# A graph-attention kernel: weights and scans of a window kept in PSUM, and both sums of a step made ahead of the query products

## The chip, the cores and the metric

The kernel runs on one core of one Trainium2 chip. The metric is the device time of one execution in microseconds (us), lower is better. Work is spread over TensorE (PE, with its weight loads PEld), VectorE (DVE), ScalarE (ACT), GpSimd (POOL, which here only issues gathers) and SyncE (SP, which only issues transfers).

## What is computed

Three layers of typed graph attention over 6250 nodes and 100000 edges sorted by destination, then a linear attention over the same nodes and an eight-expert feed-forward net. The change touches only the attention over the edges:

```
scores = jnp.sum(q_dst * kt, axis=-1) / scale
scores = scores * mu[l].T[edge_type]
m = jax.ops.segment_max(scores, dst, num_segments=N)
e = jnp.exp(scores - m[dst])
s = jax.ops.segment_sum(e, dst, num_segments=N)
w = e / (s[dst] + 1e-10)
agg = jax.ops.segment_sum(V[src] * w[..., None], dst, num_segments=N)
```

There are 8 heads of 32 values; keys and values of an edge are one gathered row of 512 words. All data are float32.

## The kernel before, in words

**Visits and steps.** Edges come in 784 tiles of 128. A tile that crosses a block of 128 destination nodes is visited once for each block, which makes 832 visits. `build_edges` (line 649 on) works in steps of four visits (NQ = 208 steps a layer, called n below), and every four steps form a window of 16 visits (VK = 52 windows a layer, called c). With three layers there are 156 windows.

**What a step does.** POOL issues four indirect DMAs (L733) into one of ten ring slots of `ring`. PE makes the query products (`expand`, L818): one-hot matrices times the table of queries, four products of 256 columns in two halves. DVE multiplies them with the gathered keys (`multiply`, L903) and sums by head (`reduce`, L909). Seven steps later (LAG = 7, `old = n - 7`) DVE multiplies the value rows by the edge weights (`weigh`, L916) and PE sums them by node (`gather_up`, two sums a step: L832 one visit, L835 clears a bank, L836 the other visit). ACT copies one bank out (`carry`, L770) and DVE adds the other (`add`, L926). ACT also builds the one-hot matrices (L744, L750, L757, L765).

**What a window does.** The softmax maximum runs as a chain of small steps through bank MISC of PSUM: PE turns the scores (`turn_scores`, L843), DVE scans them forward and back (`scan_tiles` L943, `scan_back` L948) and spreads the ends (`spread_ends`, L956), PE brings them to 8 heads (`to_heads`, L849), DVE chains visits (`chain`, L967 to L970), PE brings the result back (`to_visits`, L856), DVE masks and reduces it (`mask_heads` L976, `enter_visits` L982) and joins it to the scans (`join` L988, `join_back` L993), then `measure_gap` L1005. PE turns the maximum (`turn_most`, L863), DVE subtracts (`subtract`, L998), ACT takes the exponent straight into the ring (`exponents`, L780), and `weigh` reads it there. For the sums that go on across windows, DVE makes `diag` (L1012), PE multiplies it (`spread_gap`, L867), ACT makes the factor (`fade`, L789) and DVE rescales a row of sums (`rescale`, L934, L936).

**Order.** Every engine runs a list written out by hand in a loop over n. A step's place in its window is called `at` (DVE: n modulo 4). PE's step begins with `gather_up`, which waits for the semaphores `weighed` and `picked`; DVE's step ends with `weigh`. So PE's step n+1 begins when DVE has ended its step n. Before, DVE does the scans at 0, chain to `measure_gap` at 1, subtract and diag at 2, rescale at 3. PE's small steps before stand at the end of its step, except `to_visits`, which follows the first sum.

Of the kernel before, what the change touches and what calls it, by code (L numbers as in the profile page):

```python
# [645 lines left out]
def build_edges(nc, k, w, layer, dram):  # L646
# [12 lines left out]
    both, most = a.take([2 * P]), a.take([P])  # L659
    less = both[:, 0:P]  # L660
# [3 lines left out]
    gap, diag, decay = a.take([1]), a.take([H]), a.take([H])  # L664

    turned_at, ends_at, heads_at, most_at, factor_at = 0, P, P + 32, P + 64, 2 * P + 64
# [10 lines left out]
    def loaded(engine, n, places):  # L677
# [5 lines left out]
        "turned scanned spread chain_in chained handed masked entered joined most most_t less weights " \  # L683
        "gap diag spread_gap decay rescaled " + \
        " ".join([f"kv{j}" for j in range(RING)] + [f"cols{j}" for j in range(4)] + [f"window{j}" for j in range(3)])
    with stage(nc, "edges", names, True) as (block, s):
# [52 lines left out]
        def _(act):  # L739
# [33 lines left out]
            def exponents(c):  # L773
                act.wait_ge(s["less"], c + 1)
                first = 4 * c % RING
# [7 lines left out]
                ins.then_inc(s["weights"], 1)  # L783

            def fade(c):
                act.wait_ge(s["spread_gap"], c)
                if c >= 2:
                    act.wait_ge(s["rescaled"], c - 1)
                act.activation(decay, k.psum[:, MISC, factor_at:factor_at + H], ACT.Exp, scale=-1.0).then_inc(s["decay"], 1)  # L789
# [21 lines left out]
        def _(pe):  # L811
# [10 lines left out]
            def gather_up(p, bank):  # L822
# [3 lines left out]
                if pair == 0:  # L826
                    pe.wait_ge(s["picked"], n + 1)
                    pe.wait_ge(s["weighed"], n + 1)
                if p >= 2:
                    pe.wait_ge(s["added"], p - 1)  # L830
# [41 lines left out]
            for n in range(-1, NQ + LAG):  # L872
                old = n - LAG
                c, at = divmod(n - 3, 4)
# [19 lines left out]
                if has and at == 3 and c:  # L894
                    spread_gap(c)

        @block.vector
        def _(dve):
# [30 lines left out]
            def rescale(c, block):  # L929
# [4 lines left out]
                dve.tensor_tensor(row, row, along(decay, 2, HD), ALU.mult)  # L934
                row = k.sums[:, ds(block, 1), D:RW].rearrange("p a h -> p (a h)")
                dve.tensor_tensor(row, row, decay, ALU.mult).then_inc(s["rescaled"], 1)  # L936

            def scan_tiles(c):
                dve.wait_ge(s["turned"], c + 1)
                dve.wait_ge(s_window[c % 3], 32 * (c // 3 + 1))  # L940
                if c:
                    dve.wait_ge(s["weights"], c)
                dve.tensor_tensor_scan(both[:, 0:P], masks[c % 3][:, 0, :], k.psum[:, MISC, turned_at:turned_at + P], -BIG,  # L943
                                       ALU.add, ALU.max).then_inc(s["scanned"], 1)

            def scan_back(c):
                dve.wait_ge(s["scanned"], 2 * c + 1)
                dve.tensor_tensor_scan(both[:, P:2 * P][:, ::-1],  # L948
                                       masks[c % 3].rearrange("p a s -> p (a s)")[:, 1:P + 1][:, ::-1],
                                       both[:, 0:P][:, ::-1], -BIG, ALU.add, ALU.max).then_inc(s["scanned"], 1)  # L950

            def spread_ends(c):
# [3 lines left out]
                dve.scalar_tensor_tensor(ends, along(both[:, P - 1:P + 1], 2, SC), -1.0e9, along(k.own[:, :], 1, 2),  # L956
# [27 lines left out]
            def join(c):  # L984
                dve.wait_ge(s["entered"], c + 1)
                if c:
                    dve.wait_ge(s["most_t"], c)
                dve.scalar_tensor_tensor(most, masks[c % 3][:, 1, :], enter[:, 0:1], both[:, P:2 * P],  # L988
                                         ALU.add, ALU.max).then_inc(s["joined"], 1)

            def join_back(c):
                dve.wait_ge(s["joined"], c + 1)
                dve.scalar_tensor_tensor(most, masks[c % 3][:, 2, :], enter[:, 1:2], most,  # L993
# [26 lines left out]
            for n in range(NQ + LAG):  # L1020
# [6 lines left out]
                if has and at == 1:  # L1027
                    chain(c)
# [861 lines left out]
```

## Time and profile before

| what | value |
|---|---|
| median of 3 runs | 7189.68 us (7187.45 to 7192.55) |
| the profiled execution's own time | 7182.54 us |
| its span in the trace | 7181.0 us |
| mean granted TensorE clock | 0.956 of full |
| busy share PE, DVE, ACT, POOL over the span | 86%, 67%, 49%, 42% |

The page cuts the span into 40 slices. The stage of the edges is where POOL's digit is 7 (three times seven slices, once a layer). There DVE's digit is 8 or 9, PE's is 8 or 9, and POOL's is 7. The rest of the span is not touched by the change. Durations are of single instructions; in the timeline a matmul of float32 is two records, and consecutive records of one engine overlap by a little, so distances between starts are what adds up.

### The profile page before, as it was taken

What the parts mean: (1) busy time and instruction counts of PE and PEld (TensorE: products, weight loads), DVE (VectorE), ACT (ScalarE), POOL (GpSimd) and SP (SyncE); (2) the same over time, 40 slices, a digit from 0 to 9 for tenths busy, and PEclk for the clock granted to TensorE, in tenths of its full rate; (3) what the DMA queues carried; (4) which work ended last, traced back from release to release, by engine and by line L of the source; (5) the groups of instructions that cost most, each with busy time, mean ns of one, the idle gap of its engine ahead of it and who ended that gap; (6) DMA issues with size and microseconds to landing.
All of it is one profiled execution on the core that took longest, in us unless ns stands there. A gap on an engine that the chain in (4) does not pass through costs nothing. (4 is left out here: it accounts for less than half of the span.)

```text
span 7181.0 us, 97031 instructions
## 1 busy us (share of the span) xinstructions
PE 6204.1 (86%) x25396; PEld 4188.4 (58%) x25396; DVE 4778.0 (67%) x9039; ACT 3499.2 (49%) x7980; POOL 3013.3 (42%) x3027
## 2 busy tenths in 40 slices
PE   0888998989978899988997889999989756999999
PEld 0855555556676555555666655655556423666666
DVE  4588998965556899987454688999845584232223
ACT  0567777742245777775223577777622211222223
POOL 1177777730015777775001477777700131000000
PEclk9999999989988999998998999999999997999999
DMA  5777777730057777774003877777600201000000
GB/s 147 257 241 216 219 218 217 220 93 32 29 194 253 215 220 222 220 216 144 29 29 122 277 212 217 221 220 222 199 24 32 70 26 24 23 23 23 23 23 18
DMA packets 603202, 1010.75 MB, mean 141 GB/s; under 512 B 113687, under 2 KB 436723, under 8 KB 602835
## 3 DMA queue, kind: packets, MB, share of 16 engines
q0 software_dynamic: 207120, 674.60, 30.9%
q1 hardware_dynamic: 379107, 318.02, 14.9%
q10 hardware_dynamic: 16608, 13.97, 0.6%
q8 instruction: 141, 2.31, 0.1%
q14 instruction: 226, 1.85, 0.1%
HBM read 847.70 MB, written 158.62 MB: 140 GB/s over the span
## 5 line engine op out<-in xcount | busy, mean ns | idle before, releaser
L733 POOL DMA_INDIRECT arena<-scratch_rows,idx_key x2496 | 2680.0, 1074 | 829.7 <-issue 750.9
L818 PE MATMUL psum<-table,arena 128*128 x4992 | 1357.3, 397 | 81.0 <-ACT arena L750 63.5
L818 PEld LDWEIGHTS psum<-table,arena 128*128 128x128 f32 x4992 | 970.9, 198 | 246.1 <-issue 91.2
L832 PE MATMUL psum<-arena 128*128 128x264 f32 x2496 | 840.7, 420 | 266.3 <-issue 249.5
L381 POOL TENSOR_TENSOR arena<-arena 128x4 f32<-128x4 f32 x117 | 24.0, 205 | 2355.8 <-DVE arena L353 2355.8
L903 DVE TENSOR_TENSOR arena<-psum,arena 128x1024 f32<-128x1024 f32 x624 | 756.1, 1212 | 290.2 <-DMA arena<-scratch_rows,idx_key 260.9
L770 ACT COPY table<-psum 128x264 f32 x1248 | 464.4, 372 | 949.9 <-PE psum L836 948.8
L836 PE MATMUL psum<-arena 128*128 128x264 f32 x2496 | 921.2, 452 | 0.0
L757 ACT ACTIVATE arena<-iota_row,keycol 128x128 bf16<-128x128 f32 x2496 | 794.8, 392 | 0.0
L916 DVE TENSOR_TENSOR arena<-arena 128x1024 f32<-128x1024 f32 x624 | 756.9, 1213 | 0.3
L909 DVE TENSOR_REDUCE arena<-arena 128x32 f32<-128x1024 f32 x624 | 752.3, 1206 | 0.5
L1641 PE MATMUL psum<-arena 128*128 128x512 f32 (+1 forms) x1664 | 697.1, 570 | 1.1 <-ACT arena L1134 1.1
L1724 ACT ACTIVATE arena<-psum,arena 128x512 f32<-128x512 f32 (+1 forms) x416 | 291.5, 751 | 803.5 <-PE psum L1641 803.0
L832 PEld LDWEIGHTS psum<-arena 128*128 128x128 f32 x2496 | 441.2, 197 | 412.3 <-issue 352.8
L926 DVE SCALAR_TENSOR_TENSOR table<-table,started,psum 128x264 f32 x1248 | 599.4, 480 | 82.2 <-PE psum L836 54.4
L1832 DVE SCALAR_TENSOR_TENSOR table<-psum,arena,table 128x256 f32<-128x256 f32 x416 | 172.5, 477 | 601.9 <-PE psum L1709 601.8
L1269 PE MATMUL psum<-arena,tail 128*128 128x512 f32 (+1 forms) x1248 | 529.7, 577 | 43.1 <-ACT arena L1134 43.0
L1285 PE MATMUL psum<-tail,arena 128*128 128x256 f32 x2352 | 514.6, 379 | 1.4 <-ACT arena L1314 1.4
L1641 PEld LDWEIGHTS psum<-arena 128*128 128x128 f32 x1664 | 307.3, 191 | 325.6 <-issue 318.1
L744 ACT ACTIVATE arena<-arena,minus_col 128x512 bf16<-128x512 bf16 x624 | 450.2, 721 | 86.1 <-DMA arena<-scratch_keyrow 86.1
L1134 ACT COPY arena<-psum 128x1024 f32<-128x1024 f32 x104 | 105.2, 1011 | 777.7 <-PE psum L1123 777.7
L1285 PEld LDWEIGHTS psum<-tail,arena 128*128 128x128 f32 x2352 | 446.4, 190 | 63.3 <-ACT arena L1314 2.9
(208 smaller groups left out, 8223.2 us busy)
## 6 DMA issues: line engine op xcount, KB each, us to landing
scratch_rows<-arena SPq DMA_DIRECT2D x294, 384.0 KB, 3.0
arena<-scratch_keyrow SPq DMA_DIRECT2D x624, 128.0 KB, 4.1
arena<-scratch_rows,idx_key POOLq DMA_INDIRECT x2496, 4.2
arena<-scratch_state SPq DMA_DIRECT2D x52, 512.0 KB, 3.8
scratch_state<-arena SPq DMA_DIRECT2D x39, 512.0 KB, 2.9
arena<-scratch_state POOLq DMA_DIRECT2D x147, 128.0 KB, 3.2
arena<-scratch_masks SPq DMA_DIRECT2D x156, 96.0 KB
arena<-in_x SPq DMA_DIRECT2D x1, 6656.0 KB, 21.6
```

Of the source, the lines that this page charges most:

```text
L733: pool.indirect_dma_start(out=slots(n)[:, q, 0:KV], out_offset=None, in_=dram.rows, in_offset=bass.IndirectOffsetOnAxis(ap=k.idx_key[:, m: ...
L757: ins = act.activation(apart[:, q, :], k.iota_row[:, :], ACT.Abs, scale=-1.0, bias=k.keycol[:, 4 * n + q:4 * n + q + 1])
L818: t = pe.matmul(k.psum[:, 2 * (n % 2) + q // 2, (q % 2) * D:(q % 2 + 1) * D], pick_t[n % 2][:, q, :], k.queries[:, ds(blocks[q], 1), :].re ...
L832: pe.matmul(k.psum[:, A_BANK + pair, 0:RW], pick[n % 2][:, 2 * pair, :], rows[:, 0], start=True, stop=True)
L836: pe.matmul(k.psum[:, ds(bank, 1), 0:RW].rearrange("p a n -> p (a n)"), pick[n % 2][:, 2 * pair + 1, :], rows[:, 1], start=False, stop=Tru ...
L903: dve.tensor_tensor(keys(n), k.psum[:, b:b + 2, :].rearrange("p b (q d) -> p (b q) d", d=D), keys(n), ALU.mult).then_inc(s["multiplied"], 1)
L909: dve.tensor_reduce(scores[n // 4 % 2][:, at:at + 4 * H].rearrange("p (q h) -> p q h", h=H), keys(n).rearrange("p q (h d) -> p q h d", h=H ...
L916: dve.tensor_tensor(rows, rows, along(slots(n)[:, :, KV:KV + H], 3, HD), ALU.mult).then_inc(s["weighed"], 1)
L926: dve.scalar_tensor_tensor(row, row, k.started[:, p:p + 1], k.psum[:, A_BANK + p % 2, 0:RW], ALU.mult, ALU.add).then_inc(s["added"], 1)
L1269: t = pe.matmul(k.psum[:, 6 + j % 2, 0:nodes], w1[:, f, j * P:(j + 1) * P], unitT[:, f, 0:nodes], start=(f == 0), stop=(f == 1))
L1285: t = pe.matmul(two_banks(k, 4)[:, q, :], hidden[:, j, q * P:(q + 1) * P], w2[:, j, :], start=(j == 0), stop=(j == J - 1))
L1641: t = pe.matmul(k.psum[:, bank + f2, 0:nodes], wts[:, 2 * e + f, f2 * P:(f2 + 1) * P], of[:, f, 0:nodes], start=(f == 0), stop=(f == 1))
```

## The change

It moves three things into PSUM's bank MISC: the edge weights that `weigh` reads (ACT writes them to PSUM first, and still writes them to the ring for the sums), both scans with the joined maximum, and the factor of `rescale`. Waits are added, which keep two engines from working in that bank at once: `fade` waits for `weighed`, `spread_gap` waits for `weights`, the window's first `weigh` waits for `spread_gap`, and `gather_up` of a window's first step waits for a new semaphore `written`. PE now makes both sums first, then the query products, and the small PE steps stand between the two sums (`turn_scores`, `to_heads`, `turn_most`) or between the two halves of the query products (`to_visits`, `spread_gap`). DVE's small steps now come behind `multiply`.

The core of the diff:

```
+    turned_at, most_at, weights_at, ends_at, heads_at, factor_at, decay_at = 0, P, 2 * P, 3 * P, 3 * P + 32, 3 * P + 64, 3 * P + 72
...
             def exponents(c):
                 act.wait_ge(s["less"], c + 1)
+                act.activation(misc(weights_at, P), less, ACT.Exp, scale=-1.0).then_inc(s["weights"], 1)
...
-                ins.then_inc(s["weights"], 1)
+                ins.then_inc(s["written"], 1)
...
             def fade(c):
                 act.wait_ge(s["spread_gap"], c)
+                act.wait_ge(s["weighed"], 4 * c + 1)
...
             def spread_gap(c):
                 pe.wait_ge(s["diag"], c)
+                pe.wait_ge(s["weights"], c + 1)
...
-                c, at = divmod(n - 3, 4)
+                c, at = divmod(n - 4, 4)
                 has = 0 <= c < VK
                 if old >= 0:
                     gather_up(2 * old, row[4])
-                if has and at == 2:
-                    to_visits(c)
-                if n + 1 < NQ:
-                    expand(n + 1, row, 0)
-                if old >= 0:
-                    gather_up(2 * old + 1, row[5])
-                if n + 1 < NQ:
-                    expand(n + 1, row, 1)
-                if n + 2 < ROWS:
-                    row = loaded(mybir.EngineType.PE, n + 2, slice(0, 6))
                 if has and at == 0:
                     turn_scores(c)
                 if has and at == 1:
                     to_heads(c)
                 if has and at == 2:
                     turn_most(c)
-                if has and at == 3 and c:
+                if old >= 0:
+                    gather_up(2 * old + 1, row[5])
+                if n + 1 < NQ:
+                    expand(n + 1, row, 0)
+                if has and at == 1:
+                    to_visits(c)
+                if has and at == 2 and c:
                     spread_gap(c)
+                if n + 1 < NQ:
+                    expand(n + 1, row, 1)
...
             def weigh(n):
-                if n % 4 == 0:
-                    dve.wait_ge(s["weights"], n // 4 + 1)
+                c, at = divmod(n, 4)
+                if at == 0:
+                    dve.wait_ge(s["weights"], c + 1)
+                    if c:
+                        dve.wait_ge(s["spread_gap"], c)
                 rows = slots(n)[:, :, D:KV].rearrange("p q (h d) -> p q h d", h=H)
-                dve.tensor_tensor(rows, rows, along(slots(n)[:, :, KV:KV + H], 3, HD), ALU.mult).then_inc(s["weighed"], 1)
+                by = misc(weights_at + 4 * at * H, 4 * H).rearrange("p (q h) -> p q h", h=H)
+                dve.tensor_tensor(rows, along(by, 3, HD), rows, ALU.mult).then_inc(s["weighed"], 1)
...
-                if has and at == 1:
-                    chain(c)
-                if has and at == 2:
-                    subtract(c)
                 if n < NQ:
                     multiply(n)
...
                 if has and at == 1:
-                    mask_heads(c)
-                if has and at == 2 and c:
-                    make_diag(c)
+                    chain(c)
+                if has and at == 2:
+                    subtract(c)
...
-                if has and at == 1:
-                    enter_visits(c)
+                if has and at == 2 and c:
+                    make_diag(c)
...
                 if has and at == 1:
+                    mask_heads(c)
+                    enter_visits(c)
                     join(c)
                     join_back(c)
                     measure_gap(c)
```

The change moves instructions at three places that the prediction speaks of. In the rows below `edges_x` is the semaphore x; ISA rows set an address; 8x32 is `to_heads`, 128x32 is `to_visits`.

PE, the step of the window in which `to_heads` and `to_visits` lie, before:

```order
L849 MATMUL psum<-arena,sel 8x32 [waits edges_chained,edges_spread]
L832 MATMUL psum<-arena 128x264 [waits edges_added,edges_weighed,edges_picked]
L835 MATMUL psum<-zeros 128x264 [waits edges_carried]
L836 ISA
L836 MATMUL psum<-arena 128x264
L856 MATMUL psum<-arena,sel_back 128x32 [waits edges_masked,edges_chained]
L818 ISA [waits edges_multiplied,edges_pick_t]
L818 MATMUL psum<-table,arena 128x256
```

Before, `to_heads` comes ahead of the step's first sum and `to_visits` right behind it (L856), ahead of all query products.

PE, the same step in the changed kernel:

```order
L842 MATMUL psum<-arena 128x264
L855 MATMUL psum<-arena,sel 8x32 [waits edges_chained,edges_spread]
L838 MATMUL psum<-arena 128x264 [waits edges_added]
L841 MATMUL psum<-zeros 128x264 [waits edges_carried]
L842 ISA
L842 MATMUL psum<-arena 128x264
L822 ISA [waits edges_multiplied,edges_pick_t]
L822 MATMUL psum<-table,arena 128x256
L822 ISA
L822 MATMUL psum<-table,arena 128x256
L862 MATMUL psum<-arena,sel_back 128x32 [waits edges_masked,edges_chained]
L822 ISA
```

Now `to_heads` (L855) lies between the sums, and `to_visits` (L862) comes behind both sums and half of the query products; the other half follows it.

DVE, the next step (place 2 of the window), from the multiply to the window's first weigh, in the changed kernel:

```order
L910 TENSOR_TENSOR arena<-psum,arena 128x4x256 [waits edges_kv8,edges_expanded]
L680 TENSOR_LOAD visit_row
L1009 SCALAR_TENSOR_TENSOR arena<-psum,arena 128x128 [waits edges_written,edges_most_t]
L937 ISA [waits edges_added,edges_carried,edges_summed]
L937 SCALAR_TENSOR_TENSOR table<-table,started,psum 128x264
L1023 TENSOR_SCALAR arena<-ident,arena 8x8 [waits edges_spread_gap,edges_gap]
L916 TENSOR_REDUCE arena<-arena 128x32 [waits edges_multiplied]
L927 TENSOR_TENSOR arena<-psum,arena 128x4x256 [waits edges_spread_gap,edges_weights]
```

The subtraction (L1009) moved from ahead of the multiply to behind it, and the weigh (L927) now waits for `spread_gap` too, which PE makes behind both sums and half of its query products.

## Rows read from the trace of the kernel before

**Rows 1.** The page: the span.
```profile
span 7181.0 us, 97031 instructions
```

**Rows 2.** One stretch inside the first layer's edges (us, busy of each engine, PEclk, DMA).
```profile
409.00:1490.00 1081.00, 978.36 (x3910) 638.72 (x3909) 978.27 (x1711) 778.96 (x1868) 842.50 (x779) 0.97 0.73 218
```

**Rows 3.** Groups by line, 400 to 1300 us: count, busy us, mean ns, idle before and releasers.
```profile
L733 POOL DMA_INDIRECT arena<-scratch_rows,idx_key x647 | 701.8, 1085 | 200.2 <-issue 195.0 <-PE psum L836 5.2
...
L916 DVE TENSOR_TENSOR arena<-arena 128x1024 f32<-128x1024 f32 x163 | 197.7, 1213 | 0.0
...
L903 DVE TENSOR_TENSOR arena<-psum,arena 128x1024 f32<-128x1024 f32 x162 | 196.3, 1212 | 58.6 <-DMA arena<-scratch_rows,idx_key 58.2
```

**Rows 4.** Timeline of POOL: start us, length us, operation.
```profile
608.15 1.84 POOL L733 DMA_INDIRECT arena<-scratch_rows,idx_key  x1 [0.30 <-issue]
...
616.27 0.94 POOL L733 DMA_INDIRECT arena<-scratch_rows,idx_key  x1 [0.30 <-issue]
```

**Rows 5.** Timeline of DVE, place 1 of a window and the beginning of place 2.
```profile
607.96 1.22 DVE L916 TENSOR_TENSOR arena<-arena 128x1024 f32<-128x1024 f32 x1
609.09 0.48 DVE L926 SCALAR_TENSOR_TENSOR table<-table,started,psum 128x264 f32 x1
...
609.79 1.19 DVE L903 TENSOR_TENSOR arena<-psum,arena 128x1024 f32<-128x1024 f32 x1
611.19 0.19 DVE L976 TENSOR_TENSOR arena<-own,psum 128x32 f32<-128x32 f32 x1 [0.21 <-PE psum L856]
...
611.81 0.18 DVE L982 TENSOR_REDUCE arena<-arena 128x2 f32<-128x32 f32 x1
611.91 1.21 DVE L909 TENSOR_REDUCE arena<-arena 128x32 f32<-128x1024 f32 x1
613.03 0.34 DVE L988 SCALAR_TENSOR_TENSOR arena<-arena 128x128 f32<-128x128 bf16 x1
...
613.93 1.21 DVE L916 TENSOR_TENSOR arena<-arena 128x1024 f32<-128x1024 f32 x1
...
615.47 0.27 DVE L998 SCALAR_TENSOR_TENSOR arena<-psum,arena 128x128 f32<-128x128 f32 x1
...
617.34 0.21 DVE L1012 TENSOR_SCALAR arena<-ident,arena 8x8 f32<-8x8 f32 x1
```

**Rows 6.** Timeline of PE, the same windows.
```profile
605.61 0.61 PE L832 MATMUL psum<-arena 128*128 128x264 f32 x2
...
606.37 0.71 PE L836 MATMUL psum<-arena 128*128 128x264 f32 x2
606.92 1.03 PE L818 MATMUL psum<-table,arena 128*128 x4
608.10 0.23 PE L849 MATMUL psum<-arena,sel 128*8 128x32 f32 x2 [0.15 <-DVE arena L956]
...
610.11 0.71 PE L836 MATMUL psum<-arena 128*128 128x264 f32 x2
610.75 0.40 PE L856 MATMUL psum<-arena,sel_back 8*128 8x32 f32 x2
...
614.21 0.27 PE L863 MATMUL psum<-ident,arena 128*128 128x128 f32 x1
...
619.74 0.38 PE L867 MATMUL psum<-arena 8*128 8x8 f32 x2
```

**Rows 7.** Timeline of ACT: the copy behind a first sum.
```profile
610.95 0.38 ACT L770 COPY table<-psum 128x264 f32 x1 [1.96 <-PE psum L836]
```

**Rows 8.** Two stretches of 3.4 us: ahead of a fall of the clock, and after it.
```profile
718.50:721.90 3.40, 1.46 (x8) 0.60 (x6) 3.40 (x9) 1.53 (x3) 2.78 (x3) 0.98 0.80 237
721.90:725.30 3.40, 3.40 (x9) 2.18 (x9) 2.29 (x5) 1.77 (x6) 2.50 (x3) 0.50 0.80 228
```

**Rows 9.** Timeline of DVE at the lower clock, the wait for `to_visits`.
```profile
723.96 0.19 DVE L976 TENSOR_TENSOR arena<-own,psum 128x32 f32<-128x32 f32 x1 [1.09 <-PE psum L856]
```

More of the change, by code:

```diff
@@ L658, in build_edges @@
     scores = [a.take([P]) for _ in range(2)]
-    both, most = a.take([2 * P]), a.take([P])
-    less = both[:, 0:P]
+    less, most = a.take([P]), a.take([P])
     ends, heads, enter = a.take([2, SC]), a.take([2, SC]), a.take([2])
@@ L663, in build_edges, with misc @@
     later = [x.rearrange("p a v -> p (a v)")[:, SC + 1:2 * SC + 2] for x in hand]
-    gap, diag, decay = a.take([1]), a.take([H]), a.take([H])
-    turned_at, ends_at, heads_at, most_at, factor_at = 0, P, P + 32, P + 64, 2 * P + 64
+    gap, diag = a.take([1]), a.take([H])
+    turned_at, most_at, weights_at, ends_at, heads_at, factor_at, decay_at = 0, P, 2 * P, 3 * P, 3 * P + 32, 3 * P + 64, 3 * P + 72
+    def misc(at, count, parts=P):
+        return k.psum[0:parts, MISC, at:at + count]
     def slots(n):
@@ L682, in build_edges @@
     names = "away apart pick_t expanded multiplied reduced weighed picked summed added carried cleared weights_in " \
-        "turned scanned spread chain_in chained handed masked entered joined most most_t less weights " \
+        "turned scanned spread chain_in chained handed masked entered joined most most_t less weights written " \
         "gap diag spread_gap decay rescaled " + \
@@ L828, in gather_up @@
                     pe.wait_ge(s["weighed"], n + 1)
+                    if n % 4 == 0:
+                        pe.wait_ge(s["written"], n // 4 + 1)
                 if p >= 2:
@@ L940, in scan_tiles @@
                 dve.wait_ge(s_window[c % 3], 32 * (c // 3 + 1))
-                if c:
-                    dve.wait_ge(s["weights"], c)
-                dve.tensor_tensor_scan(both[:, 0:P], masks[c % 3][:, 0, :], k.psum[:, MISC, turned_at:turned_at + P], -BIG,
+                dve.tensor_tensor_scan(misc(turned_at, P), masks[c % 3][:, 0, :], misc(turned_at, P), -BIG,
                                        ALU.add, ALU.max).then_inc(s["scanned"], 1)
@@ L947, in scan_back @@
                 dve.wait_ge(s["scanned"], 2 * c + 1)
-                dve.tensor_tensor_scan(both[:, P:2 * P][:, ::-1],
+                dve.tensor_tensor_scan(misc(most_at, P)[:, ::-1],
                                        masks[c % 3].rearrange("p a s -> p (a s)")[:, 1:P + 1][:, ::-1],
-                                       both[:, 0:P][:, ::-1], -BIG, ALU.add, ALU.max).then_inc(s["scanned"], 1)
+                                       misc(turned_at, P)[:, ::-1], -BIG, ALU.add, ALU.max).then_inc(s["scanned"], 1)
             def spread_ends(c):
@@ L955, in spread_ends @@
                     dve.wait_ge(s["chain_in"], c)
-                dve.scalar_tensor_tensor(ends, along(both[:, P - 1:P + 1], 2, SC), -1.0e9, along(k.own[:, :], 1, 2),
+                dve.scalar_tensor_tensor(ends, along(misc(most_at - 1, 2), 2, SC), -1.0e9, along(k.own[:, :], 1, 2),
                                          ALU.max, ALU.mult).then_inc(s["spread"], 1)
@@ L985, in join @@
                 dve.wait_ge(s["entered"], c + 1)
-                if c:
-                    dve.wait_ge(s["most_t"], c)
-                dve.scalar_tensor_tensor(most, masks[c % 3][:, 1, :], enter[:, 0:1], both[:, P:2 * P],
+                dve.scalar_tensor_tensor(misc(most_at, P), masks[c % 3][:, 1, :], enter[:, 0:1], misc(most_at, P),
                                          ALU.add, ALU.max).then_inc(s["joined"], 1)
@@ L992, in join_back @@
                 dve.wait_ge(s["joined"], c + 1)
-                dve.scalar_tensor_tensor(most, masks[c % 3][:, 2, :], enter[:, 1:2], most,
+                if c:
+                    dve.wait_ge(s["most_t"], c)
+                dve.scalar_tensor_tensor(most, masks[c % 3][:, 2, :], enter[:, 1:2], misc(most_at, P),
                                          ALU.add, ALU.max).then_inc(s["most"], 1)
@@ L997, in subtract @@
                 dve.wait_ge(s["most_t"], c + 1)
-                dve.scalar_tensor_tensor(less, k.psum[:, MISC, most_at:most_at + P], -1.0e9, scores[c % 2],
+                if c:
+                    dve.wait_ge(s["written"], c)
+                dve.scalar_tensor_tensor(less, misc(most_at, P), -1.0e9, scores[c % 2],
                                          ALU.max, ALU.subtract).then_inc(s["less"], 1)
```

8 lines of the change are left out of this document (5 added, 3 removed).

## The prediction

> **What bounds the kernel now.** I read the page first: the profiled execution has a span of 7181.0 us [rows 1] and took 7182.54 us itself, 0.1% under the median of 7189.68; a change is summed against 7182.5 and the 7 us are put back at the end. Only the stage of the edges changes, and there the windows show nothing idle at first sight: in 1081 us PE and DVE are both busy for 978 us and POOL for 843 [rows 2]. So I went to the groups by line. POOL's gathers took 1085 ns each, 647 of them 701.8 us, and the idle time ahead of them is 200.2 us, of which 195.0 is its own issue [rows 3]: together 902 us of 900. POOL never rests; it is the bound. In the same 900 us there are 162 multiplies [rows 3], so a step takes 900 / 162.5 = 5.54 us and a window of four steps 22.15 us. DVE is the one that waits for POOL: 58.2 us ahead of L903 for gathered rows [rows 3], 58.2 / 40.6 windows = 1.43 us a window. Without that wait a window would be 22.15 - 1.43 = 20.72 us; this is what DVE needs as the steps are ordered now.
>
> Why POOL needs 1085 ns shows in its timeline. The issue that starts at 616.27 took 0.94 us, the one at 608.15 took 1.84 [rows 4]. The second starts under L916, the `weigh` that reads two SBUF operands, from 607.96 to 609.18 [rows 5], and ends 0.81 us after it. The first starts under an L903, which reads one operand from PSUM. So issues under `weigh` are held until it ends.
>
> **The change part by part.**
>
> (1) `weigh` reads its factor from PSUM. It becomes an operation like L903, and POOL's issues go at 0.94 + 0.30 us each [rows 4]: 16 in a window are 19.9 us, against 22.15 now. Alone this would leave DVE as the bound at 20.72.
>
> `weigh` itself does not get dearer or cheaper: with one PSUM operand the 128x1024 operation took 1212 ns, with none 1213 [rows 3]. I cost all operands that move to PSUM at nothing. The Trainium skill (VectorE: DVE Perf Modes, the section on the TRN2 errata) gives a PSUM source a fixed part of 120 cycles against 58 for SBUF at 0.96 GHz, 65 ns more an instruction; by that rule, as an estimate, some ten operations of a window would add 0.65 us and the total would be 100 us higher. The trace does not agree for this form, and the rows decide.
>
> (2) ACT has one more exponent a window (128x128 to PSUM) and the ring's copy goes off `weigh`'s path. ACT is busy 779 us of 1081 [rows 2], so some 0.3 us in 22 is covered by its idle time. If that cover were gone the cost would be 0.3 us a window.
>
> (3) The small PE steps move behind sums and products, and this is what I cost. Call W the end of a step's last `weigh`. PE's step starts there, because `gather_up` waits for `weighed`. With W = 609.18 (607.96 + 1.22) [rows 5] the first sum ends at 610.11 + 0.71 = 610.82 [rows 6], that is W + 1.64. DVE meanwhile does `add` and `multiply`. An operation starts 0.09 before the end of the last (609.09 against 609.18 [rows 5]), so `add` fills 0.40, `multiply` 1.13, `reduce` 1.12 (611.91 to 613.03 [rows 5]), and DVE is through with `multiply` at W + 1.45.
>
> Place 0: `turn_scores` follows the first sum. The similar L863 took 0.27 in a stream and ends 0.11 behind the matmul ahead of it (614.21 + 0.27 = 614.48, the products ending at 614.37) [rows 6]: W + 1.75, DVE starts 0.04 later. It could have gone at 1.45, so it waits **0.3**. Before, this step stood at the end of PE's step, with its wait on PE's side.
>
> Place 1: `to_heads` took 0.23 [rows 6] and starts 0.07 before the sum ends (610.75 against 610.82 for L856 [rows 6]): W + 1.80. The chain starts at 1.84 and fills 0.30 (0.70 from 609.09 to 609.79 [rows 5], less 0.40 for the add), then add and reduce: DVE is ready for `mask_heads` at 3.66. PE however has the second sum from 1.73, 1.54 long with a restart (1.47 in a stream, 605.61 to 607.08, plus 0.07), which ends at 3.27; the copy of the first sum, 0.13 behind it and 0.38 long [rows 7], is done at 2.15 and holds nothing here. Half of the products fills 1.03 less 0.16 of overlap [rows 6], to 4.14; `to_visits` ends 0.33 later (610.75 + 0.40 = 611.15 against 610.82 [rows 6]), at 4.47. DVE masks at 4.51, reduces 0.22 later (0.19 and the handover), joins another 0.22 later, and takes 0.90 from the join to the `weigh` (613.03 to 613.93 [rows 5]): `weigh` starts at 5.85 and ends at W + 7.06. Before, this step took 613.93 - 607.96 = 5.97 [rows 5]. **Plus 1.1**, of which 0.85 is the wait for `to_visits`, 0.4 the one for `to_heads`, less the 0.21 that L976 waits now [rows 5].
>
> Place 2: `turn_most` as at place 0, so `subtract` waits 0.3 and starts at 1.79. Behind it (0.27 less overlap [rows 5], 0.19) come add, diag (0.13) and reduce: DVE is ready for `weigh` at 3.64. `weigh` now waits for `spread_gap`. PE's second sum ends at 3.14 (here the clearing of the bank waits 0.1 for the copy), half the products at 4.01, `spread_gap` 0.31 later (0.38 less the 0.07 [rows 6]) at 4.32. `weigh` starts at 4.36: another 0.7. **Plus 1.0**. The exponents do not decide: `less` is there at 2.1, the weights at about 2.5.
>
> Place 3 has no PE step. `fade` waits for the `weigh` of W and for ACT, at about W + 1.0, and `rescale` needs it at 1.45: nothing. `written` is two steps early: nothing.
>
> Sum: 0.3 + 1.1 + 1.0 = **2.4 to 2.5 us a window**, all on the path W to W, since PE's next step starts only at the next W. A window is 20.72 + 2.46 = 23.2 us, 1.03 more than now. POOL at 19.9 is then covered.
>
> (4) The clock. In 1081 us it was granted at 0.97 [rows 2], so 6% of the time was at 1.2 GHz and PE lost 3%, 0.66 us a window. Ahead of one fall PE was busy 1.46 of 3.40 us; the next stretch was granted 0.50, of 2.4 GHz [rows 8]. There the wait for `to_visits` was 1.09 us [rows 9] where it is 0.21 otherwise. Now most of such losses disappear in the wait for POOL. After the change PE's results are what DVE waits for, and PE rests 1.6 us in one piece at the end of place 1 (from 5.5 to 7.1), where before it had its longest rests around waits for gathers. I take 0.3 us a window more; the bounds are 0 (as many falls, still absorbed) and 1.5 (a fall in every window, half of 3.4 us less a little).
>
> Total: 20.72 + 2.46 + 0.3 = 23.5 us a window, +1.33, times 156 windows = +207 us. 7182.5 + 207 + 7 = 7397; with the small terms rounded down (diag, handovers) I say 7390 us.
>
> **The rivals.**
>
> A, faster: POOL is freed and the small steps hardly hold DVE. That decides if they add less than 1.43 us a window. At none the window is 20.72, and the time 7189.7 - 156 x 1.43 = 6967 us. The Trainium skill (SBUF — State Buffer, Who interferes with whom) says that a DVE instruction with two SBUF inputs contends with a GpSimd instruction that reads SBUF, and one with a single SBUF input does not; the trace agrees, 1.84 us against 0.94 [rows 4], so this rule speaks for this rival. Against it: both waits of 0.7 and more follow from the order of PE's own list, and lengths in it hardly scatter. 8%.
>
> B, slower still: the clock falls in every window, since PE rests 1.6 us in a row there. A window is 20.72 + 2.46 + 1.5 = 24.7, +2.5, 7580 us. For it: [rows 8]. Against it: most rests of about 1 us have no fall behind them, at a mean of 0.97. 7%.
>
> C, it nearly cancels: POOL's release and the waits come out within 0.1 us a window. It would need 1 us of my waits to be absorbed, as by a `to_visits` that PE runs ahead of the products, which its list excludes. 3% within 0.2% (14 us, what a measurement of this kernel can tell from no change), 2% for slower by less than the range's lower end.
>
> D, the change doesn't free POOL, as other two-operand DVE work takes the place: POOL would still be near 22 us, below the 23.5 of DVE, so the time stays the forecast's.
>
> **How the numbers follow.** Forecast 80%, with D in it: 7390 us. The range 7260 to 7500: the low end takes 0.3 us a window less waiting and no clock term (+0.5 us a window and the 7 us, rounded), the high end 0.7 more from the clock. Left out are A and C below and B above. Faster 0.08, same 0.03, slower 0.89.
>
> **What would show it.** Right: POOL's L733 mean near 950 ns and POOL waiting for the sums; no wait of L910 (the multiply) for gathers; DVE idle ahead of L985 (mask) some 0.8 us and ahead of L927 at place 2 some 0.7, each 52 times a layer; ahead of L952, L976, L1009 0.3 to 0.4; a window of 23 to 24 us. Wrong: L733 still near 1085; the multiply still waits for gathers; L927's mean far from 1213; a granted clock below 0.93 in the edges would be B.

## The result: 4.4% slower, and the profile after

The changed kernel takes 7503.66 us (median of 4 runs, 7497.42 to 7523.2) against 7188.57 before; the ratio is 1.0443, 95% interval 1.0423 to 1.0462. That is 315 us more, 2.02 us for each of 156 windows, so a window of four steps went from 22.15 to 24.17 us by this sum. The profiled execution has this span and these busy shares:

```profile
span 7501.4 us, 97805 instructions
...
PE 6461.0 (86%) x25396; PEld 4222.4 (56%) x25396; DVE 4807.4 (64%) x9039; ACT 3533.8 (47%) x8136; POOL 2695.2 (36%) x3027
```

Groups by line of the changed kernel, 400 to 1300 us, the stretch of [rows 3]:

```profile
L735 POOL DMA_INDIRECT arena<-scratch_rows,idx_key x602 | 569.6, 946 | 331.5 <-PE psum L842 183.4 <-issue 148.1
...
L927 DVE TENSOR_TENSOR arena<-psum,arena 128x1024 f32<-128x1024 f32 x151 | 183.3, 1214 | 57.3 <-PE psum L874 57.3
L910 DVE TENSOR_TENSOR arena<-psum,arena 128x1024 f32<-128x1024 f32 x150 | 182.0, 1213 | 0.0
...
L952 DVE TENSOR_TENSOR_SCAN psum<-arena,psum 128x128 f32<-128x128 bf16 x38 | 16.3, 429 | 9.8 <-PE psum L849 9.8
...
L1009 DVE SCALAR_TENSOR_TENSOR arena<-psum,arena 128x128 f32<-128x128 f32 x37 | 10.8, 291 | 20.6 <-PE psum L869 20.6
...
L985 DVE TENSOR_TENSOR arena<-own,psum 128x32 f32<-128x32 f32 x37 | 7.0, 188 | 29.8 <-PE psum L862 29.8
...
L976 DVE COPY arena<-arena 8x1 f32<-8x1 f32 x37 | 5.2, 142 | 11.2 <-PE psum L855 11.2
```

POOL is free, as the prediction said: its issue (L735) went from a mean of 1085 ns to 946, and it now waits 183.4 us for sums. The multiply (L910) waits for no gather any more. In their place stand waits for PE's small steps: L952 9.8 us in 38, L976 11.2 in 37, L985 29.8 in 37, L1009 20.6 in 37, and the weigh (L927) 57.3 us, all of it for L874, which is `spread_gap`.

The timeline of DVE shows place 1 and place 2 of one window, the same steps as [rows 5]:

```profile
651.43 1.22 DVE L927 TENSOR_TENSOR arena<-psum,arena 128x1024 f32<-128x1024 f32 x1
...
654.48 0.14 DVE L976 COPY arena<-arena 8x1 f32<-8x1 f32 x1 [0.30 <-PE psum L855]
...
657.18 0.19 DVE L985 TENSOR_TENSOR arena<-own,psum 128x32 f32<-128x32 f32 x1 [0.81 <-PE psum L862]
...
658.53 1.21 DVE L927 TENSOR_TENSOR arena<-psum,arena 128x1024 f32<-128x1024 f32 x1
...
661.52 0.29 DVE L1009 SCALAR_TENSOR_TENSOR arena<-psum,arena 128x128 f32<-128x128 f32 x1 [0.26 <-PE psum L869]
...
664.15 1.23 DVE L927 TENSOR_TENSOR arena<-psum,arena 128x1024 f32<-128x1024 f32 x1 [0.67 <-PE psum L874]
```

Place 1 runs from weigh to weigh, 651.43 to 658.53, 7.10 us (before 5.97). Place 2 runs to 664.15, 5.62 us. The waits are 0.30, 0.81, 0.26 and 0.67. Before, place 2 ran from 613.93 [rows 5] to the weigh at 619.00, 5.07 us, of which 0.46 was a wait for gathered rows, so 4.61 without it:

```profile
616.19 1.22 DVE L903 TENSOR_TENSOR arena<-psum,arena 128x1024 f32<-128x1024 f32 x1 [0.46 <-DMA arena<-scratch_rows,idx_key]
...
619.00 1.20 DVE L916 TENSOR_TENSOR arena<-arena 128x1024 f32<-128x1024 f32 x1
```

The mean wait of the weigh is 57.3 / 37 = 1.55 us a window, though, not 0.67: many windows look otherwise. DVE, three windows earlier:

```profile
585.59 1.21 DVE L927 TENSOR_TENSOR arena<-psum,arena 128x1024 f32<-128x1024 f32 x1
...
588.58 0.29 DVE L1009 SCALAR_TENSOR_TENSOR arena<-psum,arena 128x128 f32<-128x128 f32 x1 [0.26 <-PE psum L869]
...
592.73 1.23 DVE L927 TENSOR_TENSOR arena<-psum,arena 128x1024 f32<-128x1024 f32 x1 [2.19 <-PE psum L874]
```

Here place 2 took 592.73 - 585.59 = 7.14 us, and the weigh waited 2.19. PE's timeline says why:

```profile
584.13 1.13 PE L822 MATMUL psum<-table,arena 128*128 x4
586.89 0.68 PE L838 MATMUL psum<-arena 128*128 128x264 f32 x2 [1.64 <-issue]
...
590.43 1.88 PE L822 MATMUL psum<-table,arena 128*128 x4
592.23 0.38 PE L874 MATMUL psum<-arena 8*128 8x8 f32 x2
```

PE rested 1.64 us ahead of place 2. Then half of the query products took 1.88 us, where 1.03 is usual. The windows of the same stretch, with the granted clock in the column behind POOL's busy time:

```profile
585.30:588.70 3.40, 1.80 (x8) 1.13 (x8) 3.11 (x6) 0.26 (x2) 2.06 (x3) 1.00 0.74 202
588.70:592.10 3.40, 3.40 (x9) 1.95 (x7) 1.84 (x4) 3.37 (x10) 0.94 (x1) 0.50 0.35 129
```

PE was busy 1.80 us of 3.40 while the clock was granted in full, and in the next 3.4 us it was granted 0.50 of 2.4 GHz, that is 1.2 GHz.

The rest alone does not settle it. The window shown first has the same rest, and no fall behind it:

```profile
659.84 0.68 PE L838 MATMUL psum<-arena 128*128 128x264 f32 x2 [1.64 <-issue]
```

There PE was busy 1.76 us from 658.20 to 661.60, and the clock was granted in full in these 3.40 us and in the next. The whole stretch from 430 to 1400 us has 41 windows. Place 2 took 5.61 or 5.62 us in 14 of them, at a granted clock of 1.00, and 7.08 to 8.67 us in the other 27, at 0.61 to 0.76; the mean is 6.88. The other three places hardly differ from window to window. So the clock fell in two windows of three, and a fall cost about 1.9 us; what decides in which windows it falls stays open.

Over the first layer's edges the granted clock was 0.94 in the changed kernel (430 to 1560 us), against 0.97 [rows 2].

### The profile page after: what moved, and what is told of

Read it like the earlier page. It is cut to its first block and busy times, and to the rows that moved or that the text cites. A ratio compares the mean times of both kernels' runs of the same rounds, so it can differ in the third digit from the quotient of the medians.

```text
span 7501.4 us, 97805 instructions
## 1 busy us (share of the span) xinstructions
PE 6461.0 (86%) x25396; PEld 4222.4 (56%) x25396; DVE 4807.4 (64%) x9039; ACT 3533.8 (47%) x8136; POOL 2695.2 (36%) x3027
## 3 DMA queue, kind: packets, MB, share of 16 engines
q14 instruction: 229, 1.88, 0.1%
## 5 line engine op out<-in xcount | busy, mean ns | idle before, releaser
L735 POOL DMA_INDIRECT arena<-scratch_rows,idx_key x2496 | 2362.0, 946 | 1420.9 <-PE psum L842 743.3
L822 PE MATMUL psum<-table,arena 128*128 x4992 | 1339.2, 404 | 80.1 <-ACT arena L752 61.6
L838 PE MATMUL psum<-arena 128*128 128x264 f32 x2496 | 890.9, 441 | 406.8 <-issue 379.3
L822 PEld LDWEIGHTS psum<-table,arena 128*128 128x128 f32 x4992 | 982.7, 202 | 243.3 <-issue 86.3
L842 PE MATMUL psum<-arena 128*128 128x264 f32 x2496 | 991.9, 482 | 0.0
L927 DVE TENSOR_TENSOR arena<-psum,arena 128x1024 f32<-128x1024 f32 x624 | 757.5, 1214 | 249.5 <-PE psum L874 249.5
L838 PEld LDWEIGHTS psum<-arena 128*128 128x128 f32 x2496 | 416.9, 203 | 696.9 <-issue 630.0
L910 DVE TENSOR_TENSOR arena<-psum,arena 128x1024 f32<-128x1024 f32 x624 | 757.1, 1213 | 76.9 <-DMA arena<-scratch_rows,idx_key 52.9
L842 PEld LDWEIGHTS psum<-arena 128*128 128x128 f32 x2496 | 408.9, 206 | 171.5 <-issue 38.3
L1650 PEld LDWEIGHTS psum<-arena 128*128 128x128 f32 x1664 | 307.4, 191 | 325.9 <-issue 318.4
```

Source lines behind the costliest of these rows:

```text
L735: pool.indirect_dma_start(out=slots(n)[:, q, 0:KV], out_offset=None, in_=dram.rows, in_offset=bass.IndirectOffsetOnAxis(ap=k.idx_key[:, m: ...
L822: t = pe.matmul(k.psum[:, 2 * (n % 2) + q // 2, (q % 2) * D:(q % 2 + 1) * D], pick_t[n % 2][:, q, :], k.queries[:, ds(blocks[q], 1), :].re ...
L838: pe.matmul(k.psum[:, A_BANK + pair, 0:RW], pick[n % 2][:, 2 * pair, :], rows[:, 0], start=True, stop=True)
L842: pe.matmul(k.psum[:, ds(bank, 1), 0:RW].rearrange("p a n -> p (a n)"), pick[n % 2][:, 2 * pair + 1, :], rows[:, 1], start=False, stop=Tru ...
L910: dve.tensor_tensor(keys(n), k.psum[:, b:b + 2, :].rearrange("p b (q d) -> p (b q) d", d=D), keys(n), ALU.mult).then_inc(s["multiplied"], 1)
L927: dve.tensor_tensor(rows, along(by, 3, HD), rows, ALU.mult).then_inc(s["weighed"], 1)
```

## The experiments

The theory was that the order of PE's own list makes DVE wait, and that the clock falls after PE's rest at the end of place 1. The rivals were that the use of PSUM itself costs, and that place 2 is long for another reason.

**One small step earlier at a time.**

The moves in PE's list, in short:

```
 gather_up(2 * old + 1, row[5])
+to_visits at place 1          (visits_early, both_early)
+spread_gap at place 2         (gap_early, both_early)
 expand(n + 1, row, 0)
-to_visits at place 1          (visits_early, both_early)
-spread_gap at place 2         (gap_early, both_early)
 expand(n + 1, row, 1)
```

> Only to_visits moves, from behind half of the query products to right behind the second sum. Theory (PE's order sets the waits, and the clock falls after PE's rest at the end of place 1): the wait of the mask at place 1 goes from 0.85 us to about 0, place 1 of a window from 7.09 to 6.24 us; PE's rest behind it shrinks from 1.6 to 0.8 us, so most falls of the clock go and place 2 comes down from a mean of 7.0 to 5.7; window 22.0 us, total near 7160 us. If the falls stay it is 7370. Rival (the waits come with the use of PSUM itself, the order of the products does not matter): within 20 us of 7504.

> Only spread_gap moves, from behind half of the query products to right behind the second sum. Theory: the wait of the first weigh at place 2 goes from 0.72 to about 0 and place 2 without a fall of the clock from 5.64 to 4.92 us; PE's rest of 1.6 us at place 1 stays, so the falls stay, in two windows of three; window 23.2 us, total 7350. Rival (the order does not matter): 7504 within 20 us.

> Both small steps move to right behind the second sum. Theory: both waits go, window 5.26 + 6.24 + 4.92 + 4.82 = 21.2 us plus 0.2 for a few falls of the clock, total near 7075 us, under the kernel before, since POOL needs only 19.9 a window. Rival (POOL or the gathers bind again below 22 us): 7190 or more, with the multiply waiting for gathers.

Measured: visits_early 7171.55 us (ratio to before 0.9984, 0.9974 to 0.9995), gap_early 7425.68 (1.0351, 1.0282 to 1.0421), both_early 7091.46 (0.9874, 0.9856 to 0.9891). In visits_early no wait for `to_visits` is left among DVE's groups (L985 has 0.0 us of idle time before it). PE's rest at the end of place 1 is 0.77 us instead of 1.64 (at 615.63), and the falls of the clock are gone as well: the granted clock over 430 to 1400 us is 1.00.

```profile
430.00:1400.00 970.00, 887.42 (x3535) 550.09 (x3533) 891.47 (x1548) 711.01 (x1734) 668.97 (x708) 1.00 0.76 221
```

Moving one small product gave back 332 us, more than the 315 that the change had lost. Place 1 got 0.87 us shorter in the mean (7.10 to 6.23), 135 us of them, and place 2, with the falls gone, 1.26 (6.88 to 5.63), 196 us; that the clock costs so much is asked by itself in the next experiment. gap_early came 76 us above what was expected. Groups of gap_early:

```profile
L927 DVE TENSOR_TENSOR arena<-psum,arena 128x1024 f32<-128x1024 f32 x151 | 182.9, 1211 | 18.4 <-PE psum L874 18.4
L910 DVE TENSOR_TENSOR arena<-psum,arena 128x1024 f32<-128x1024 f32 x150 | 182.2, 1215 | 33.3 <-PE psum L822 31.5
...
L985 DVE TENSOR_TENSOR arena<-own,psum 128x32 f32<-128x32 f32 x37 | 7.0, 188 | 29.8 <-PE psum L862 29.8
```

The wait of the weigh (L927) went from 57.3 us to 18.4, but the multiply (L910), which had none, now waits 31.5 us for products (L822), and L985 still 29.8. The clock was granted at 0.92 over 430 to 1400 us, 0.94 in the changed kernel. A fall now reaches into place 3: places 2 and 3 together take a mean of 11.54 us, against 9.92 in both_early, which has the same order there and no fall. So the falls cost 1.6 us a window and not less than in the changed kernel; the expectation had them cheaper, and that was wrong.

both_early came within 16 us of its expectation, in part by luck. The expected 0.2 us a window for falls did not come, as the granted clock is 1.00; but place 3 took 5.03 us where 4.82 was expected.

**PE's rest filled.** On the changed kernel, with six products more a window, whose result nobody reads.

```
 expand(n + 1, row, 1)
+if has and at in (1,) and n < NQ:
+    pe.wait_ge(s["multiplied"], n + 1)
+    for _ in range(6):
+        pe.matmul(k.psum[:, 2 * (n % 2), 0:P], k.ident[:, :], k.ident[:, :], start=True, stop=True)
```

> The changed kernel with six more products of 128 columns (identity times identity, into a bank of query products that is free then) in PE's rest at the end of place 1; the output is the same. Theory (the falls of the clock after that rest cost 1.3 us a window): the granted clock in the edges goes from 0.93 to near 1, place 2 is 5.6 us in all windows, window 22.8, total 7290. Rival (place 2 is long for another reason, as the wait for the exponents or for ACT): 7504 or more, by the added work.

Measured: 7302.54 us (1.0166, 1.0148 to 1.0183), 201 us less than the changed kernel, 1.29 us a window, by adding work. The windows of fill_rest, and PE's timeline with the added products (L904) and a rest of 0.30 us:

```profile
430.00:1500.00 1070.00, 1004.56 (x4314) 653.73 (x4314) 948.66 (x1643) 753.18 (x1838) 709.97 (x751) 1.00 0.73 212
```

```profile
600.19 1.50 PE L904 MATMUL psum<-ident 128*128 128x128 f32 x12
601.99 0.68 PE L838 MATMUL psum<-arena 128*128 128x264 f32 x2 [0.30 <-issue]
```

The granted clock is 1.00, and place 2 takes a mean of 5.62 us in 43 windows, none above 5.98, where it had 6.88; the other places are as they were. That accounts for 1.26 of the 1.29 us. This is the price of the falls, by itself.

**Where the weights stand.** In ring_weights (on the changed kernel) and both_ring (on both_early) the weigh reads the ring in SBUF again; everything else stays.

```
-dve.wait_ge(s["weights"], c + 1)
+dve.wait_ge(s["written"], c + 1)
...
-dve.tensor_tensor(rows, along(by, 3, HD), rows, ALU.mult)
+dve.tensor_tensor(rows, rows, along(slots(n)[:, :, KV:KV + H], 3, HD), ALU.mult)
```

> The changed kernel, but weigh reads its weights from the ring in SBUF again and waits for written. Theory (POOL is off the path in the changed kernel, so its holds behind weigh cost nothing there): POOL's gather issue back from 946 to 1050 ns or more in the mean, total 7504 within 20 us. Rival (weigh from PSUM has a price or a gain of its own, as a later start of the window's first weigh): a shift of over 30 us.

> Both small steps early, and weigh reads from the ring again. Theory (two SBUF operands hold POOL's issues, and POOL then binds near 22.1 us a window, as in the kernel before): 7190 us, the multiply waiting for gathers, against 7091 with weights in PSUM. Rival (the gain of both_early is only PE's order): 7091 within 15 us.

Measured: ring_weights 7464.35 us (1.0389, 1.0371 to 1.0408), both_ring 7090.28 (0.9864, 0.9847 to 0.988). Groups of ring_weights and of both_ring:

```profile
L735 POOL DMA_INDIRECT arena<-scratch_rows,idx_key x605 | 637.9, 1054 | 262.4 <-issue 156.3 <-PE psum L842 106.1
...
L926 DVE TENSOR_TENSOR arena<-arena 128x1024 f32<-128x1024 f32 x151 | 184.9, 1225 | 52.3 <-PE psum L874 52.3
```

```profile
L735 POOL DMA_INDIRECT arena<-scratch_rows,idx_key x672 | 653.6, 973 | 247.4 <-issue 166.8 <-PE psum L842 80.7
...
L926 DVE TENSOR_TENSOR arena<-arena 128x1024 f32<-128x1024 f32 x169 | 204.6, 1211 | 0.0
```

The holds came back, 1054 ns a mean issue in ring_weights, and cost nothing that shows there, but the time is 39 us lower. The theory allowed 20, and the rival had asked for a shift of over 30. The weigh itself is no shorter, 1225 ns against 1214. Its wait is 52.3 us where it was 57.3, and the granted clock is 0.95 over 500 to 1300 us where it was 0.94: from 430 to 1400 us place 2 is long in 22 windows of 41 and not in 27, which makes its mean 6.69 us and not 6.88, 30 us over 156 windows. So most of the shift is fewer falls; why fewer is open. In both_ring my theory failed: 7090 us and not 7190. An issue is held on average only to 973 ns, and POOL still waits 80.7 us for sums, so it does not bind. The gain of both_early over the kernel before is there without weights in PSUM, so PE's and DVE's order makes it, and the home of the weights has no part in it. This holds for the new order; the kernel before, in its own order and with nothing but the weights moved, was not run.

**POOL released later.** Why POOL bound the kernel before and not both_ring was asked with the same late release on both homes: ring_late_release is both_ring with it, psum_late_release is both_early with it.

```
-pool.wait_ge(s["summed"], 2 * (n - RING) + 2)
+pool.wait_ge(s["summed"], 2 * (n - RING) + 3)
```

> Both small steps early, weights read from the ring, and POOL's gathers of a step begin behind the first sum of the step after, one and a half us later in the step than in both_ring. Theory (how long an issue is held depends only on where in weigh it starts, and both_ring is quick because its release puts it at weigh's end): POOL's mean issue goes from 973 to about 1080 ns and POOL binds again near 22 us a window, total near 7190. Rival (with PE's new order the hold never binds): 7090 within 15 us.

> Both small steps early, weights read from PSUM, and POOL released by the later sum as in ring_late_release. This tells apart the two readings of ring_late_release (7201 us, gathers waited for): Theory (the holds behind weigh make POOL late, and the home of the weights is worth about 110 us where POOL has no slack): within 15 us of 7091, POOL's mean issue 945 ns, no wait of the multiply for gathers. Rival (the later release alone costs the ring's slack, holds or not): 7180 or more, with the multiply waiting for gathers.

Measured: ring_late_release 7201.32 us (1.0012, 0.9998 to 1.0025), psum_late_release 7139.71 (0.9931, 0.9909 to 0.9952). The second lies between its theory and its rival, and both readings hold a part: the later release costs 48 us without any hold (7139.71 - 7091.46), and the holds cost 62 more (7201.32 - 7139.71). These runs were made at different times; by the ratios to the kernel before, measured beside each, the parts are 0.57% and 0.81%, 41 and 58 us. Groups of ring_late_release and of psum_late_release:

```profile
L735 POOL DMA_INDIRECT arena<-scratch_rows,idx_key x647 | 660.5, 1021 | 240.3 <-issue 183.1 <-PE psum L842 57.2
...
L910 DVE TENSOR_TENSOR arena<-psum,arena 128x1024 f32<-128x1024 f32 x163 | 198.6, 1218 | 42.4 <-DMA arena<-scratch_rows,idx_key 36.3 <-PE psum L822 1.2
```

```profile
L735 POOL DMA_INDIRECT arena<-scratch_rows,idx_key x663 | 626.5, 945 | 275.3 <-issue 160.8 <-PE psum L842 114.4
...
L910 DVE TENSOR_TENSOR arena<-psum,arena 128x1024 f32<-128x1024 f32 x167 | 203.5, 1219 | 29.8 <-DMA arena<-scratch_rows,idx_key 24.0
```

So in these four kernels the home of the weights is worth something only where POOL has little slack, and the mean issue is 1021 ns with holds against 945 without. The expected 1080 ns was too high, and the expected bound at POOL is only partly seen, since it still waits 57.2 us.

**Was POOL the bound before?** The kernel before with three gathers a step:

```
-for q in range(4):
+for q in range(4 if n < RING else 3):
...
-dve.wait_ge(s_kv[n % RING], 64 * (n // RING + 1))
+dve.wait_ge(s_kv[n % RING], 64 + 48 * (n // RING))
```

> The kernel before with three gathers a step instead of four from the eleventh step on: the fourth visit of each step works on rows left in its ring slot, so a quarter of the gathered edges is not read. This takes away POOL's bound and nothing of DVE's or PE's work. Theory (POOL, held by weigh, bound the kernel before at 22.15 us a window, and DVE needs 20.4 to 20.7): 6930 to 6970 us and no wait of the multiply for gathers. Rival (DVE and PE need 22 themselves): 7150 or more.

Measured: 6940.21 us (0.9646, 0.9628 to 0.9665).

```profile
L733 POOL DMA_INDIRECT arena<-scratch_rows,idx_key x528 | 572.2, 1084 | 327.3 <-PE psum L836 219.4 <-issue 107.9
...
L903 DVE TENSOR_TENSOR arena<-psum,arena 128x1024 f32<-128x1024 f32 x176 | 212.4, 1207 | 0.0
```

In 900 us there are 175.5 steps, 20.5 us a window, and no wait for gathers. DVE and PE of the kernel before need 20.5; the other 1.6 were POOL. This kernel leaves out a quarter of the gathered rows, so its transfers are fewer too and not only POOL's issues; that it was the issues rests on [rows 3], where POOL was issuing or between two issues for 897 of 900 us. The clock is granted at 1.00 here from 430 to 1400 us, against 0.97 before, so the 20.5 are without falls.

**Two orders more on DVE.** Both stand on both_early. both_reduce_first reduces ahead of the scan at place 0; sums_before_chain also puts the add of the first sum ahead of the chain and of the subtraction.

The two orders, in short:

```
 multiply(n)
+if n < NQ and at == 0: reduce(n)
 scan_tiles(c) at place 0
-chain(c) at place 1; subtract(c) at place 2         (sums_before_chain)
 rescale, add(2 * old)
+chain(c) at place 1; subtract(c) at place 2         (sums_before_chain)
```

> Both small steps early, and at place 0 DVE reduces ahead of the forward scan, so that its 0.34 us of wait for turn_scores is filled. Theory: place 0 from 5.26 to 4.92 us, total 7091 - 156 x 0.33 = 7040. Rival (PE needs about 5 us a step and binds there; the multiply of the next step waits for its products): less than half of that, 7070 or more.

> Both small steps early, the reduce first at place 0, and at places 1 and 2 DVE adds the first sum ahead of the chain and of the subtraction, so that part of the wait for the small PE steps is filled. Theory: 0.1 us less at each of the two places, less what the multiply of place 3 waits more for PE: 7079 - 25 = 7055 us. Rival (PE is the bound there by now): 7079 within 8 us.

Measured: both_reduce_first 7079.13 us (0.9848, 0.9831 to 0.9864), the quickest here of the kernels that gather all rows, 1.5% under the kernel before; sums_before_chain 7127.34 (0.9911, 0.9895 to 0.9927). The first gained 12 us, not 51. DVE in both_reduce_first, place 0, and the multiply and the rescale of place 3:

```profile
618.40 1.22 DVE L910 TENSOR_TENSOR arena<-psum,arena 128x1024 f32<-128x1024 f32 x1
619.65 1.22 DVE L916 TENSOR_REDUCE arena<-arena 128x32 f32<-128x1024 f32 x1
...
621.50 0.42 DVE L957 TENSOR_TENSOR_SCAN psum<-arena,psum 128x128 f32<-128x128 bf16 x1
621.96 0.19 DVE L965 SCALAR_TENSOR_TENSOR arena<-psum,own 128x32 f32<-128x32 f32 x1
...
613.58 1.23 DVE L910 TENSOR_TENSOR arena<-psum,arena 128x1024 f32<-128x1024 f32 x1
614.72 0.42 DVE L945 TENSOR_TENSOR table<-psum,table 128x256 f32 x1
```

No wait for the scores is left at place 0, yet it went only from 5.26 to 5.19 us, 0.07 x 156 = 11 us. In both_early the scan started 1.47 us after the multiply, 0.33 later than the 1.14 of L945 here. Of this 0.33, 0.11 is lost again because the reduce, which reads what the multiply wrote, starts 1.25 us after it. Another 0.13 is lost because `spread_ends` (L965), now right behind the back scan (L957) that it reads, starts 0.46 us after it, where the reduce had started after 0.33. The rival's time came, but not by its cause: the multiply waits 5.3 us in 900, and 5.2 in both_early. The second order lost 48 us where 25 were to be gained. DVE in sums_before_chain:

```profile
601.10 1.20 DVE L927 TENSOR_TENSOR arena<-psum,arena 128x1024 f32<-128x1024 f32 x1
...
602.86 1.23 DVE L910 TENSOR_TENSOR arena<-psum,arena 128x1024 f32<-128x1024 f32 x1 [0.15 <-PE psum L822]
604.24 0.42 DVE L945 TENSOR_TENSOR table<-psum,table 128x256 f32 x1 [0.15 <-ACT psum L793]
...
606.40 1.22 DVE L927 TENSOR_TENSOR arena<-psum,arena 128x1024 f32<-128x1024 f32 x1
...
614.59 0.49 DVE L937 SCALAR_TENSOR_TENSOR table<-table,started,psum 128x264 f32 x1 [0.25 <-PE psum L842]
```

DVE waits 0.25 for the sum at place 1 instead of 0.30 for `to_heads`, so nothing is filled. The loss is at place 3 (601.10 to 606.40, 5.30 us): its mean is 5.33 us against 5.03 in both_reduce_first, 47 us over 156 windows. The wait of 0.15 for products is not new, for the multiply starts as late in both. New is the wait for ACT's factor (L793): the rescale (L945) starts 1.38 us after the multiply, and 1.14 after it in both_reduce_first. The subtraction of place 2 comes later, and ACT, which makes the exponents ahead of the factor, now waits for it: 22.4 us in 900 ahead of L777, where it was 0.0.

**The scans back in SBUF**, on both_early. The back scan and both joins move in the same way:

```
-dve.tensor_tensor_scan(misc(turned_at, P), masks[c % 3][:, 0, :], misc(turned_at, P), -BIG,
+dve.tensor_tensor_scan(both[:, 0:P], masks[c % 3][:, 0, :], misc(turned_at, P), -BIG,
...
```

> Both small steps early, but both scans and the join write and read SBUF as in the kernel before; the weights stay in PSUM. Theory (the home of the scans is worth nothing, only that of the weights is): 7091 within 15 us, POOL's issue at 946 to 970 ns. Rival (operands in PSUM are dearer by a fixed part each): 15 to 40 us faster.

Measured: 7089.2 us (0.9866, 0.9849 to 0.9883), 2 us from both_early. The forward scan, of which only the output moved, takes 421 ns with it in SBUF and 429 with it in PSUM. The second join, of which only a source moved, takes 352 ns with it in SBUF:

```profile
L1003 DVE SCALAR_TENSOR_TENSOR arena<-arena 128x128 f32<-128x128 bf16 x42 | 14.8, 352 | 1.5
```

and 348 with it in PSUM, in both_early:

```profile
L1002 DVE SCALAR_TENSOR_TENSOR arena<-arena,psum 128x128 f32<-128x128 bf16 x42 | 14.6, 348 | 1.5
```

## Why the prediction failed in its size

The direction held, and so did the mechanism of the waits; the term for the clock was too small. The time, 7503.66, lies 3.7 us above the range and 114 us above the 7390 forecast.

- **What bounded before**: POOL, held by the weigh. Right: 1085 to 946 ns after, and 20.5 us a window once POOL is relieved, where the sum had 20.72. Moving the weights was not needed to get below POOL's 22.15, as both_ring shows.
- **The waits for small steps**, forecast at 0.34, 1.09 and 1.06 us. Measured in an undisturbed window: 0.26 at place 0 (L952, 9.8 / 38); 7.10 - 5.97 = 1.13 at place 1; at place 2 5.62 - 4.61 = 1.01. Right to 0.1 us each, with `to_visits` at 0.81 where 0.85 was said and `spread_gap` at 0.67 where 0.72 was said.
- **The clock**, forecast at 0.3 us a window with 0 and 1.5 as bounds. This is the step that failed. It cost 1.29 us a window (fill_rest). The prediction named the rest of 1.6 us at the end of place 1, where PE then rested 1.64, and had a fall behind a stretch in which PE was busy 1.46 of 3.40 us [rows 8]. But it took the mean clock of the kernel before as its guide, and gave the case in which the clock falls in every window 7%. At 1.5 us a fall, 0.3 us is a fall in one window of five. Both factors were too small: the clock fell in 27 windows of 41, and a fall cost 1.5 us (7.13 - 5.62) or up to 3 us, 1.9 in the mean, where 1.5 was taken for one. Rival B is not what happened, as a third of the windows had no fall; its time lay near because each fall cost more than it said. Its sign, a granted clock below 0.93 in the edges, was not met, at 0.94: a mean clock says little of what a fall costs at the place where it comes.
- **How the terms add up**. The clock was 0.99 us a window above its term, 154 us. The other terms were a little too large: 24.17 - 1.29 leaves 22.9 us for a window without falls, where the sum had 23.2. Of that, 0.2 is its base of 20.72, which still held falls and small waits of the kernel before. These 0.3 us hid some 45 us of the miss.
- **The ends of the range** do not follow from their words. For the low end, 1.33 less 0.3 of waiting and 0.3 of clock is 0.73 us a window, which makes 7303 us and not 7260. For the high end, 1.33 and 0.7 more make 7506 and not 7500. The high end allowed 1.0 us a window for the clock; it cost 1.29.
- **The price of PSUM operands**, nothing. Right: the weigh takes 1214 ns against 1213 [rows 3]. The fixed extra for a PSUM source that the Trainium skill gives (VectorE: DVE Perf Modes, the section on the TRN2 errata), 65 ns by its figures, is not seen in these forms: 1 ns more at the weigh, and 4 ns less at the second join.
- **Rival A**, that the freed POOL makes it faster: POOL was freed, 946 ns an issue with one SBUF operand in the weigh and 1054 with two in the same order of steps. The rule that it leaned on (the Trainium skill, SBUF — State Buffer, Who interferes with whom: a DVE instruction with two SBUF inputs contends with a GpSimd instruction that reads SBUF) agrees with both numbers. The gain that it stood for is real (before_three_gathers, 6940), but the waits cost more than it gives.
- **Not foreseen**: that a better order alone, with the weights left in the ring, would run below POOL's old bound (both_ring, 7090.28 us).

## What to carry to other kernels

When one engine is freed, walk the next one's list from the semaphore that starts its step, and write down when each small product ends; that walk was right here to 0.1 us a place, and moving one small product decided 332 us. Before such a walk is turned into a time, look for the longest rest of TensorE that the new order makes and for how often it comes: the mean clock of the old order does not tell what the new one will get. Price a fall by what it adds to the step in which it comes, 1.5 to 3 us here, and fill the rest with products nobody reads to measure it. A product that another engine waits for belongs ahead of work that nobody waits for.

## What the runs showed of the hardware

- Falls of TensorE's clock from 2.4 to 1.2 GHz came behind a rest of 1.64 us in one piece (PE busy 1.80 of 3.40 us), though not behind each: in 27 windows of 41. They were gone, at a granted 1.00, with a rest of 0.30 us and small ones beside it (fill_rest) and with one of 0.77 us (visits_early). Filling the rest with products nobody reads gained 201 us.
- The same weigh with two SBUF operands held the gather issues to a mean of 1085 ns in the kernel before, and to 1054, 1021 and 973 in three others (ring_weights, ring_late_release, both_ring). They differ in when in a step POOL issues, and in how long a step is; that an issue is held only for what is left of the weigh fits [rows 4, 5], but the phases were not set one by one.
- At two places of both_reduce_first, a DVE operation that reads what the one just ahead of it wrote starts 0.11 to 0.13 us later than one that does not: a reduce 1.25 us after its multiply against 1.14 for the rescale, and `spread_ends` 0.46 us after the back scan against 0.33 for the reduce in both_early. An order that filled a loss of 0.33 us in this way kept 0.07 of it.
